# Bias rows of a decoder block's projections in split fp32r, with new orders on every engine

### Which function is being tuned?

```python
x = inp.reshape(B, T, H, ch)                     # H = 16, ch = 16
logA = jnp.einsum('hoc,bthc->btho', W_logA, x)[..., 0] + b_logA[:, 0]
XBC = jax.nn.silu(jnp.einsum('hoc,bthc->btho', W_XBC, x) + b_XBC)
X, Bm, Cm = XBC[..., :ch], XBC[..., ch:ch + N], XBC[..., ch + N:]
diff = cum[..., :, None] - cum[..., None, :]     # cum: running sum of logA
A_ss = jnp.where(causal, jnp.exp(diff), 0.0)     # masked before exp as well
G = jnp.einsum('bihn,bjhn->bhij', Cm, Bm)
Y = jnp.einsum('bhij,bjhc->bihc', A_ss * G, X)
gate = jnp.einsum('hoc,bthc->btho', W_gate, x) + b_gate
Yg = (gate * Y).reshape(B, T, D)
return Yg @ W_out.T + b_out
```

### What does the change do?

`brow` is loaded a second time, to `bsrc`, which was filled with zeros before. DVE rounds it to fp32r (`bhl[:, 0]`) and subtracts to get the rest (`bhl[:, 1]`). `tok` and `bc` now do the product with x first and add the bias last, as two fp32r matmuls on one partition each; the first `tok` and the first `bc` still add `brow` in fp32. In `tok` one bias matmul now spans both halves `u`. TensorE's list begins with eleven full matmuls in place of nine, each with banks of its own. All five engines get new orders; `soft` on ACT also waits for all of `tok` and `bc`, which it did not name before.

```diff
@@ TensorE: tok @@
-                pe.wait_ge(one, 1)
-                pe.wait_ge(ld_br, DMA)
-                for u in range(2):
-                    for q in range(4):
-                        v = brow[32 * q:32 * q + 1, WT * u:WT * u + WT]
-                        v = strided(v[:, 0:1], [CH + WB, 2], [1, CH + 2]) if last else v
-                        eng.matmul(bk[:, BANK * q + w * u:BANK * q + w * u + w], ones[32 * q:32 * q + 1, :], v,
-                                   start=u == 0, stop=False)
                 pe.wait_ge(ld_a, DMA)
                 pe.wait_ge(x_ready(t), DMA)
                 for u in range(2):
                     for q in range(4):
-                        i = eng.matmul(bk[:, BANK * q + w * u:BANK * q + w * u + w], x[32 * q:32 * q + 32, u, :], v,
-                                       start=False, stop=u == 1)
+                        eng.matmul(bk[:, BANK * q + w * u:BANK * q + w * u + w], x[32 * q:32 * q + 32, u, :],
+                                   part(wt[32 * q:32 * q + 32, WT * u:WT * u + WT], 1), start=u == 0, stop=False)
+                pe.wait_ge(one, 1)
+                if raw:
+                    pe.wait_ge(ld_br, DMA)
+                else:
+                    pe.wait_ge(b_split, 2)
+                for end in (True,) if raw else (False, True):
+                    v, o = (brow, ones) if raw else (bhl[:, int(end), :], onesr)
+                    for q in range(4):
+                        i = eng.matmul(bk[:, BANK * q:BANK * q + 2 * w], o[32 * q:32 * q + 1, :],
+                                       part(v[32 * q:32 * q + 1, 0:2 * WT], 2), start=False, stop=end)
                 i.then_inc(tok_mm, 1)
@@ TensorE: bc @@
-                for u in range(2):
-                    for q in range(4):
-                        eng.matmul(bk[q // 2][:, at:at + GW], brow[32 * q:32 * q + 1, w:w + WB],
-                                   ones[32 * q:32 * q + 1, :].unsqueeze(1).to_broadcast([1, 2, 128]), start=u == 0, stop=False)
...
+                raw = g == kind == 0
...
+                for u in range(2):
+                    for last in (True,) if raw else (False, True):
+                        v, o = (brow, ones) if raw else (bhl[:, int(last), :], onesr)
+                        for q in range(4):
+                            at, w = BANK * (q % 2) + GW * u, 2 * WT + WB * (2 * kind + u)
+                            i = eng.matmul(bk[q // 2][:, at:at + GW], v[32 * q:32 * q + 1, w:w + WB],
+                                           o[32 * q:32 * q + 1, :].unsqueeze(1).to_broadcast([1, 2, 128]), start=False,
+                                           stop=last and u == 1)
@@ TensorE: order, up to the first y @@
-            warm(0, 9, 0)
+            warm(0, 5)
+            warm(1, 0)
...
+            warm(10, 4)
             bc(0, 0, 4, 6)
             tok(4, 0)
...
             tok(6, 0)
-            tok(7, 4)
-            cum(1, 3)
-            suffix(2)
+            cum(1, 4)
+            tok(7, 0)
+            keys(5)
+            suffix(6)
             diff(0, 0, 0)
-            keys(7)
-            values(6)
+            values(7)
             bc(1, 0, 4, 2)
-            bc(1, 1, 0, 6)
-            gmat(0, 0, 4)
-            pre_state(2)
-            diff(0, 1, 4)
-            diff(1, 0, 6)
-            state_turn(0, 3)
+            bc(1, 1, 6, 0)
+            pre_state(4)
+            diff(0, 1, 6)
+            diff(1, 0, 2)
+            gmat(0, 0, 0)
+            gmat(0, 1, 4)
+            state_turn(0, 6)
...
@@ ACT @@
                 eng.dma_start(brow[0:97:32, :], a["brow"]).then_inc(ld_br, DMA)
+                act.wait_ge(b_zero, 1)
+                eng.dma_start(bsrc[0:97:32, :], a["brow"]).then_inc(ld_br2, DMA)
@@ DVE @@
                 eng.memset(ones, 1.0).then_inc(one, 1)
+                eng.memset(bsrc[0:97, :], 0.0).then_inc(b_zero, 1)
...
+            def rows_split():
+                src, hi, lo = bsrc[0:97, :], bhl[0:97, 0, :], bhl[0:97, 1, :]
+                dve.wait_ge(ld_br2, DMA)
+                eng.tensor_copy(hi, src).then_inc(b_split, 1)
+                dve.wait_ge(b_split, 1)
+                eng.tensor_tensor(lo, src, hi.bitcast(F), ALU.subtract).then_inc(b_split, 1)
@@ GpSimd: order, first half @@
+            v_pads()
+            zeros()
             matrices()
             la_init()
-            zeros()
+            x_resid(0)
+            x_resid(1)
+            x_resid(2)
+            x_resid(3)
             decay(0, 0)
-            x_resid(0)
+            w_top(0)
             decay(0, 1)
-            x_resid(1)
+            w_rest(0, 0)
+            decay(1, 0)
+            decay(1, 1)
+            rstd(0, 0)
             w_top(1)
-            decay(1, 0)
...
```

More of the change, by code:

```diff
@@ L37 @@
 WC = 2 * WB
-WARM = 9
 TOK_ORDER = (4, 0, 1, 2, 3, 5, 6, 7)
@@ L154, in build @@
         mT = sb("mx_turned", [128, 2, 128], R)
+        with nc.sbuf_tensor("b_rows_2", [128, BROW], F) as bsrc, nc.sbuf_tensor("b_rows_split", [128, 2, BROW], R) as bhl:
+            pass
         PT = sb("probs", [S, 2, 4, 4, 128])
@@ L188, in build @@
             sem("ld_" + n) for n in ("a", "br", "b", "c", "d", "e", "kv", "w", "xr", "w1", "w2"))
+        ld_br2, b_zero, b_split = sem("ld_br2"), sem("b_zero"), sem("b_split")
         one, mats, la_zero, la_one, s_zero, x_zero, v_zero, mx_zero = (
@@ L249, in _, with warm, part @@
             pe = Waits(eng)
-            def warm(k, n, at):
+            def warm(k, at):
                 bk = banks.take(pe, at, 1, (warm_mm, k + 1))
                 pe.wait_ge(one, 1)
-                for _ in range(n):
-                    i = eng.matmul(bk, onesr[:, :], onesr[:, :].unsqueeze(1).to_broadcast([128, 4, 128]), start=True, stop=True)
-                i.then_inc(warm_mm, 1)
+                eng.matmul(bk, onesr[:, :], onesr[:, :].unsqueeze(1).to_broadcast([128, 4, 128]), start=True,
+                           stop=True).then_inc(warm_mm, 1)
             def tok(t, at):
                 x, k = x_of(t), NTH[t]
-                last = t == NP + NT - 1
+                last, raw = t == NP + NT - 1, k == 1
                 w = 2 * (CH + 2) if last else WT
+                def part(v, n):
+                    return strided(v[:, 0:1], [WT, n], [CH + WB, 2], [1, CH + 2]) if last else v
                 bk = b_tok[t] = banks.take(pe, at, 4, (tok_silu, k))
-                pe.wait_ge(one, 1)
-                pe.wait_ge(ld_br, DMA)
-                for u in range(2):
-                    for q in range(4):
-                        v = brow[32 * q:32 * q + 1, WT * u:WT * u + WT]
-                        v = strided(v[:, 0:1], [CH + WB, 2], [1, CH + 2]) if last else v
-                        eng.matmul(bk[:, BANK * q + w * u:BANK * q + w * u + w], ones[32 * q:32 * q + 1, :], v,
-                                   start=u == 0, stop=False)
                 pe.wait_ge(ld_a, DMA)
@@ L276, in tok @@
                     for q in range(4):
-                        v = wt[32 * q:32 * q + 32, WT * u:WT * u + WT]
-                        v = strided(v[:, 0:1], [CH + WB, 2], [1, CH + 2]) if last else v
-                        i = eng.matmul(bk[:, BANK * q + w * u:BANK * q + w * u + w], x[32 * q:32 * q + 32, u, :], v,
-                                       start=False, stop=u == 1)
+                        eng.matmul(bk[:, BANK * q + w * u:BANK * q + w * u + w], x[32 * q:32 * q + 32, u, :],
[10 more added lines that the diff above has]
+                                       part(v[32 * q:32 * q + 1, 0:2 * WT], 2), start=False, stop=end)
                 i.then_inc(tok_mm, 1)
@@ L312, in bc @@
                 b_bc[k], b_bc[k + 1] = bk
-                pe.wait_ge(one, 1)
-                pe.wait_ge(ld_br, DMA)
-                for u in range(2):
-                    for q in range(4):
-                        at, w = BANK * (q % 2) + GW * u, 2 * WT + WB * (2 * kind + u)
-                        eng.matmul(bk[q // 2][:, at:at + GW], brow[32 * q:32 * q + 1, w:w + WB],
-                                   ones[32 * q:32 * q + 1, :].unsqueeze(1).to_broadcast([1, 2, 128]), start=u == 0, stop=False)
                 pe.wait_ge(ld_b, DMA)
@@ L325, in bc @@
                         at, w = BANK * (q % 2) + GW * u, WC * u + WB * kind
[L326 to L329, removed]
+                        eng.matmul(bk[q // 2][:, at:at + GW], wb[32 * q:32 * q + 32, w:w + WB],
+                                   x_pair(g)[32 * q:32 * q + 32, u, :, :], start=u == 0, stop=False)
+                pe.wait_ge(one, 1)
+                raw = g == kind == 0
+                if raw:
+                    pe.wait_ge(ld_br, DMA)
+                else:
+                    pe.wait_ge(b_split, 2)
+                for u in range(2):
[6 more added lines that the diff above has]
+                                           stop=last and u == 1)
+                            if last and u == 1 and q % 2 == 1:
+                                i.then_inc(bc_mm, 1)
             def cum(n, at):
```

(190 more changed lines are left out.)

### Where does the old version spend its time?

How to read it: one execution, slowest core, us unless ns; L and a number is a source line. 1 busy time by engine, 2 the same in 40 slices (tenths; PEclk the granted TensorE clock), 3 DMA queues, 4 the chain that set the end, 5 groups by cost and what they waited for, 6 DMA issues and landing times.

```text
span 149.1 us, 3941 instructions; the slowest of 8 cores (143.7 to 149.1 us)
## 1 busy us (share of the span) xinstructions
PE 138.8 (93%) x1737; PEld 115.5 (77%) x1737; DVE 74.7 (50%) x159; ACT 55.2 (37%) x87; POOL 41.9 (28%) x60
## 2 busy tenths in 40 slices
PE   7999989999999999999999999993899999999970
PEld 5689979995687877677686778861688999999970
DVE  2001040220610317687579698788346379758662
ACT  3055363646326543431533304114102636318300
POOL 6000000000500049094054988007910100153011
PEclk9999999999999999999999999999655599999996
DMA  4999992000000000000000000000000000001101
GB/s 129 215 311 317 307 347 79 0 4 0 0 0 0 4 0 4 2 2 4 0 7 4 0 0 4 4 0 0 4 0 0 4 0 0 4 0 37 35 33 38
DMA packets 2041, 7.10 MB, mean 48 GB/s; under 512 B 228, under 2 KB 740, under 8 KB 1640
## 3 DMA queue, kind: packets, MB, share of 16 engines
q1 hardware_dynamic: 2016, 6.84, 15.0%
q10 hardware_dynamic: 8, 0.01, 0.0%
HBM read 6.33 MB, written 0.52 MB: 46 GB/s over the span
## 4 chain that ended last, share of the span: by engine, by line
PE 85%; DVE 7%; issue 3%; ACT 2%; POOL 1%; POOLq 0%; ACTq 0%; DVEq 0%
PE banks L524 9%; PE banks L496 6%; PE banks L367 6%; PE banks L535 6%; PE banks L271 6%; PE banks L279 5%; PE banks L318 5%; PE banks L326 5%; PE banks L356 4%; PE banks L439 3%; PE banks L256 3%; PE banks L384 3%; PE banks L504 3%; PE banks L477 2%; DVE kv_in L970 2%
## 5 line engine op out<-in xcount | busy, mean ns | idle before, releaser
L1194 POOL TENSOR_TENSOR ln<-ln,early 128x1 f32<-128x1 f32 x12 | 6.7, 557 | 52.2 <-DVE ln L964 52.2
L1181 POOL TENSOR_TENSOR xd<-bx_main,decay 128x128 f32<-128x128 f32 x6 | 2.5, 413 | 48.5 <-ACT decay L712 48.5
L923 DVE TENSOR_TENSOR decay<-banks,decay 128x1024 f32<-128x1024 f32 x8 | 9.8, 1222 | 11.5 <-PE banks L367 8.3
L524 PE MATMUL banks<-x_turned,w_top 128*128 128x256 f32 x64 | 13.4, 310 | 0.0
L692 ACT ACTIVATE bc<-banks 128x1024 f32<-128x1024 f32 x8 | 7.9, 1024 | 14.2 <-PE banks L326 14.2
L535 PE MATMUL banks<-w_top,hidden 128*128 128x256 f32 x64 | 12.0, 284 | 0.0
L524 PEld LDWEIGHTS banks<-x_turned,w_top 128*128 128x128 f32 x64 | 11.0, 208 | 0.4 <-issue 0.2
L271 PE MATMUL banks<-b_rows,onesr 1*128 1x162 f32 (+1 forms) x128 | 10.4, 469 | 0.5 <-ACT bx_prefix L677 0.5
L271 PEld LDWEIGHTS banks<-b_rows,onesr 1*128 1x128 f32 x128 | 9.2, 329 | 1.3 <-ACT bx_prefix L677 0.8
L279 PE MATMUL banks<-early 32*128 32x162 f32 (+1 forms) x128 | 10.2, 464 | 0.0
L367 PE MATMUL banks<-bc 64*128 64x128 f32 x128 | 10.2, 304 | 0.0
(11 more groups left out here) (135 smaller groups left out, 297.5 us busy)
## 6 DMA issues: line engine op xcount, KB each, us to landing
w_raw<-in_w SPq DMA_DIRECT2D x2, 1024.0 KB, 18.0
early<-in_early SPq DMA_DIRECT2D x3, 384.0 KB, 6.5
w<-in_w SPq DMA_DIRECT2D x1, 1152.0 KB, 13.1
kv_in<-in_kv SPq DMA_DIRECT2D x1, 737.0 KB, 9.7
x_resid<-in_x SPq DMA_DIRECT2D x1, 512.0 KB, 15.0
out<-res SPq DMA_DIRECT2D x4, 128.0 KB, 1.7
early<-in_early SPq DMA_DIRECT2D x1, 308.0 KB, 3.9
early<-in_early SPq DMA_DIRECT2D x1, 256.0 KB, 5.9
```

Source lines behind the costliest of these rows:

```text
L524: last = eng.matmul(bk[:, BANK * i:BANK * i + GW], w[:, k, c], uT[:, x, g, k, :], start=k == x == 0 and w is w1h, stop=k == 1 and w is w1r)
L923: eng.tensor_tensor(e, b_g[h], e, ALU.mult).then_inc(ag, 1)
```

### How long did it take before?

| what | value |
|---|---|
| time, median of 3 runs | 150.86 us (150.81 to 150.91) |
| the profiled execution: its own time | 152.34 us |
| its span on the slowest core (core 1) | 149.1 us |
| spans of the eight cores | 143.7 to 149.1 us |
| TensorE matmul busy | 138.8 us (93%) |
| VectorE (DVE) busy | 74.7 us (50%) |
| ScalarE (ACT) busy | 55.2 us (37%) |
| GpSimd (POOL) busy | 41.9 us (28%) |
| share of the chain that ended last | PE 85%, DVE 7%, issue 3%, ACT 2% |

### What was expected?

TensorE was taken to bound the kernel from the first microsecond to about 60, at half clock. Bias savings of 6.1 us less 0.9 for two more matmuls net 5.2; forecast 145.5 us, between 141.5 and 148.7.

### Did it help?

The kernel now needs 6.2% less time.

The changed kernel took 141.36 us (140.40 to 141.92, 4 runs) against 150.88 us for the kernel before on the same chip: a ratio of 0.938, with a 95% interval of 0.934 to 0.943. That is 9.5 us, where 5.4 were forecast. In some executions the cores of a die show a lower granted clock than in others and the kernel takes longer; ratios are of the undisturbed ones, and a time is the median of all executions of its kernel.

What follows compares the result with a forecast made beforehand.

Steps and rivals of the forecast that it cites:

- Bias rows at half their price: TensorE's token tiles and `bc` groups: two fp32r passes replace four, saving 3.2, about 0.3 and 2.6 us, 6.1 in all.
- Net 5.2 us at the head: TensorE's head: 6.1 us saved on bias rows less 0.9 for two more full matmuls, all on the path.
- The new orders pull both ways and count as zero: Reordered engine lists: effects both ways by about a microsecond, counted as zero.
- the stage bound by DVE keeps its waits: Later stage bound by DVE, behind TensorE's head: its waits stay as they were.
- The strongest way to end slower: Later clock rise plus GpSimd holding back first tiles, ending at about 151.6 us; chance 0.10 for slower.
- its first part: Dense stretch L367 into L304 taken apart by eight-partition diffs: clock rises some 8 us later, giving back 4 us.
- The second part: GpSimd's `w_top(0)` and `w_rest(0, 0)`, now ahead of `decay(1, 0)`, hold back the first tiles by 2 us more.
- Eleven matmuls in place of nine give a further microsecond: Start of TensorE's head: may lift the clock on every core, a further microsecond or more, left out of the sum.

### Why was the prediction right on the direction and short on the size?

The forecast was 145.5 us, 5.4 us faster (its terms add up to 5.2); measured were 141.36 us, 9.5 us faster, at the lower edge of a range that began at 141.5. The main cause of the measured outcome is two separate gains. One is the bias rows in two fp32r matmuls, which shortens TensorE's head. The other is one GpSimd subtraction moved away from a DVE instruction that it held up, which saves idle time of TensorE and the fall of its clock behind it. With the split bias alone the kernel took 144.26 us and with the one subtraction moved alone 145.01, both against 149.54 on the same chip; with both it took 139.16. The forecast had the first gain in full and none of the second.

- **Bias rows at half their price: right.** The forecast took four fp32 passes against two of fp32r, for a token tile 1.08 us down to 0.54 and for a `bc` 1.71 down to 0.86. Measured were 0.55 and 0.85. The Trainium skill (FP8 and Floating Point Precision, TensorE Precision Notes) says that true fp32 takes four passes through the array; the halving with two fp32r matmuls agrees.
- **Net 5.2 us at the head: right in its sum, by terms that were each off.** The second `bc` pair ended at 41.95 us in place of 47.16, 5.2 us earlier. But on a core that never left half clock in its head, in the variant with that one subtraction put back, it ended at 44.63 us, only 2.5 us earlier: the first product starts at 7.51 us there and not at 5.25, which is 2.3 us for the leading matmuls and the load that `bc` now waits for first, where 0.9 was counted. The split is worth 4.8 us there and not 6.1. Part of the rest is a new wait: TensorE idles 0.40 us at 29.8 us, ahead of a token tile, for ScalarE's silu of an earlier one, which the kernel before doesn't; the remainder isn't traced. The other 2.7 us of the slowest core came from the clock in its head, full to about 13 us. The core before ran its first product at half clock (2.09 us against 1.15). Whether that is the change's doing or luck isn't shown: the first product ran at half clock on three of eight cores before, on one of eight after, and on two of eight with the subtraction put back. The prediction had named a clock gain and left it out of the sum.
- **The new orders pull both ways and count as zero, and the stage bound by DVE keeps its waits: this is the step that failed.** The trace before had it plain: a DVE instruction on 128 x 256 elements at 2.42 us beside others of the same kind at 0.41, next to a GpSimd subtraction of 2.34 us, and then 12.5 us of TensorE at a clock of 0.53. The change moves that subtraction to an earlier place in GpSimd's list. The move saved 2.1 us before `x1_turn(3)` and 5.0 us after it. Putting this one call back into the changed kernel cost 6.3 us (147.65 against 141.36, on two chips), with that DVE instruction, the normalization of the last tile, at 2.43 us again and the clock down on seven of eight cores. The idle part is the same on every core: from the first to the last turn of a normalized tile (`x1_turn`) all eight cores take 38.60 us before, 38.60 with the split alone, 38.49 with the subtraction put back, and 36.48 to 36.59 in every kernel where it stands early. So of the 9.5 us some 7 came from a term that the forecast put at zero, and the rest of the new orders took back 2.4 on the slowest core.
- **The strongest way to end slower: its first part happened, on three of eight cores.** It said that the dense stretch in which the clock rose is taken apart, and that this gives back 4 us. The stretch from the end of the last B and C products (`bc(1, 1)`) to the turn of the first normalized tile (`x1_turn(0)`) grew from 18.20 to 20.57 us on the slowest core, half of that, and stays at 18.74 where the old orders are kept with both gains. On one core it took 22.07 us, 3.8 more than the 18.3 that are the most in the kernel before, and on the five cores that reached it at full clock 16.7. Some 0.4 us of it are another meeting of DVE and GpSimd, a normalization that takes 1.63 us in place of 1.19. Moving `gmat(0, 0)` back ahead of `pre_state` did bring the clock up earlier, but TensorE idled 1.71 us behind it, the clock was down again on five cores and the kernel took 143.87 us, so the stretch can't be mended by this move alone. Which of the orders costs the rest isn't settled. The second part, GpSimd holding back the first tiles by 2 us, wasn't tested by itself.
- **Eleven matmuls in place of nine give a further microsecond, by full clock on every core: not borne out.** With nine the changed kernel has a ratio of 0.938, and with eleven 0.938, and with eleven one of eight cores still ran its first product at half clock.

On the fall of the clock two things count. In the old orders, with the subtraction out of the way, 6 of 16 profiled cores still fell (split or not); in the new orders with the subtraction early none of 24 did, while with it in its old place 23 of 24 fell, in old orders and new. The subtraction in its old place is what brings the fall; the new orders decide what is left. That it is TensorE's order among them is likely, as its idle time there differs, but not shown, since the lists of DVE, ScalarE and GpSimd changed with it.

### What carries over to other kernels?

Before costing what a diff does to the busiest engine, look in the profile for one instruction whose longest case is many times its shortest, and ask which engine ran beside it: 2 us of DVE time hidden there decided 7 us of this kernel. The late dip of the granted clock cost the slowest core 5 us by itself, so treat idle time of TensorE ahead of it as costing more than its length. And cost every reordered list, also that of an engine with a 30% share: here the list of GpSimd held as much as the arithmetic did.

### What did the runs show of the hardware?

- DVE's `norm` (one fp32 input and output in SBUF, 128 x 256) took 2.42 us beside a GpSimd subtraction that reads and writes SBUF and 0.41 us without it, and it ended 0.15 us behind the subtraction on each of the 24 profiled cores where the two met. Beside GpSimd's rounding of weights (1.89 us) it took 1.63 us and beside its mask (1.11 us) 1.19, and ended 0.15 us behind those as well. So its length was set by what was left of GpSimd's instruction: it waited for it whole, it didn't share. The Trainium skill (SBUF — State Buffer, Who interferes with whom) says that a DVE instruction in one of its modes with two ports and a GpSimd instruction exclude each other for the full instruction, and lists `tensor_scalar` among those that can enter such a mode. The trace agrees.
- Two cores of one run, with the same program and the same idle time of TensorE (0.56, 0.61 and 0.24 us ahead of `x1_turn(3)`, `query` and `score`), parted at 103 us: one kept full clock, one fell to half for some 10 us. The Trainium skill (TensorE: Matmul & The Clock Gate, What's actually happening) says that the window the chip looks at runs freely and isn't reset by the kernel. The two cores agree with that, and no run here tests it by itself. The spans of the eight cores of the changed kernel, 130.4 to 139.2 us, spread by the clock ahead of `x1_turn(0)`: the end of `bc(1, 1)` lies between 37.0 and 42.0 us, the next stretch takes 16.7 to 22.1 us, and from `x1_turn(0)` to the end all cores agree within 0.1 us.
- A TensorE without idle time can stay at half clock. Core 3 of the changed kernel was busy for 31.59 of 32 us, on matmuls of one, eight and 32 partitions for the most part, at a granted clock of 0.50. Its windows (PE, PEld, DVE, ACT, POOL, clock, DMA):

```profile
10.00:18.00 8.00, 6.05 (x112) 4.71 (x109) 2.02 (x6) 7.11 (x8) 0.00 (x0) 0.96 1.00 321
18.00:50.00 32.00, 31.59 (x308) 24.56 (x301) 7.86 (x22) 15.47 (x18) 9.48 (x10) 0.50 0.16 57
```

- The record of the granted clock can be wrong. Core 1 of the kernel before has 1.00 for all of its first 100 us, while its L367 took 2.01 us at 47 us and 1.09 at 54. The duration of one repeated instruction is the better witness.
